# Gate logits of the experts as a transposed tile of four rows, and the set-up of attention 1 and 2 moved

### Which function is being tuned?

```python
h = _modulate(_ln(x), sh_msa, sc_msa)
qkv = (h @ w_qkv + b_qkv).reshape(B, N, 3, nh, hd).transpose(2, 0, 3, 1, 4)
q, k, v = (qkv[0], qkv[1], qkv[2])
attn = jax.nn.softmax(jnp.einsum('bhqd,bhkd->bhqk', q, k) * hd ** (-0.5), axis=-1)
o = jnp.einsum('bhqk,bhkd->bhqd', attn, v).transpose(0, 2, 1, 3).reshape(B, N, C)
x = x + g_msa[:, None, :] * (o @ w_proj + b_proj)
xf = _modulate(_ln(x), sh_mlp, sc_mlp).reshape(-1, C)
gate_logits = xf @ w_gate
topk_logits, topk_idx = jax.lax.top_k(gate_logits, TOP_K)
gates = jax.nn.softmax(topk_logits, axis=-1)
cw = jnp.sum(jax.nn.one_hot(topk_idx, NUM_EXPERTS, dtype=xf.dtype) * gates[..., None], axis=1)
hmid = jax.nn.gelu(jnp.einsum('tc,ech->eth', xf, w1) + b1[:, None, :], approximate=True)
eo = jnp.einsum('eth,ehc->etc', hmid, w2) + b2[:, None, :]
moe = jnp.einsum('te,etc->tc', cw, eo).reshape(B, N, C)
return x + g_mlp[:, None, :] * moe
```

### What was edited?

In the experts the logits are computed as four split products into one tile of four rows by 512 tokens, from hi and lo, with the gate's weights as stationary operand; ScalarE copies the tile, and four products with an identity turn it back to tokens by experts. The split copies of the gate's weights are made ahead of the stage's first step, from w_main and from four small loads. In attention 1 and 2 the block of set-up is gone: VectorE keeps the small fills, GpSimd blanks stack and va, and pick is made once, in the adapter, by GpSimd. Two tiles of the adapter now lie in a part of another.

```diff
@@ -99,6 +99,7 @@
         phalf = sb("phalf", [P, 1])
         zero = sb("zero", [P, 1])
         gain = sb("gain", [P, 4])
+        pick = sb("pick", [P, H, T], BF16)
         gate_all = sb("gate_all", [P, 2, B, D])
 
         consts_in = sem("consts_in")
@@ -188,8 +189,8 @@
                 adac = early_t[:, 2600:2600 + 4 * D].rearrange("p (x n) -> p x n", x=2)
                 tail_rep = early_t[:, 3200:3712].rearrange("p (x s k f) -> p x s k f", x=2, s=2, f=32)
                 araw = ey[:, :, :].rearrange("p q j -> p (q j)").rearrange("p (x n) -> p x n", x=2)
-                x2 = tsb("x2", [P, PAIRS, R])
-                xx2i = tsb("xx2i", [P, PAIRS, R])
+                x2 = early_t[:, 3072:4096].rearrange("p (q j) -> p q j", j=R)
+                xx2i = early_t[:, 2048:3072].rearrange("p (q j) -> p q j", j=R)
 
                 pt_in, sign_in, cond_in, skew_in, ada_in, x_in = (tsem(k) for k in "pt_in sign_in cond_in skew_in ada_in x_in".split())
                 th_done, sil_done, sct_done, sc_done = (tsem(k) for k in "th_done sil_done sct_done sc_done".split())
@@ -280,7 +281,11 @@
                         pool.wait_ge(stacked, 3)
                         for j, scale in enumerate((1 / 24, 1 / 120, 2.0)):
                             nc.gpsimd.tensor_scalar(i2_half[:, j, :], i2[:, :], scale, None, ALU.mult).then_inc(stacked, 1)
-                        pool.wait_ge(stacked, 6)
+                        nc.gpsimd.memset(pick[:, :, :], 0.0).then_inc(stacked, 1)
+                        for n, r in enumerate(range(0, P, 32)):
+                            pool.wait_ge(stacked, 7 + n)
+                            nc.gpsimd.tensor_copy(pick[r:r + H, :, :], ident[r:r + H, r:r + H].unsqueeze(2).to_broadcast([H, H, T])).then_inc(stacked, 1)
+                        pool.wait_ge(stacked, 11)
                         pool.wait_ge(rep_set, 3)
                         pool.wait_ge(ada_ev, 2)
                         for x in range(2):
@@ -975,7 +980,7 @@
 
         names = ("hn_done ht_mm ht_done qkv_mm qkv_done square_done ssum_done rq_done qkn_done high_done va_done rest_done "
                  "midp_done low_done hi_done lo_done qs_mm qs_done ks_mm ks_done s_mm max_done neg_done q2_mm q2_done st_mm exp_done "
-                 "pv_mm ot_done back_mm rsum_done at_done at_mm at_ev proj_mm upd_done x_new stat_done aggr_done var_new rstd_new ms_done set_done ng_mm ng_done ln_done newt_done").split()
+                 "pv_mm ot_done back_mm rsum_done at_done at_mm at_ev proj_mm upd_done x_new stat_done aggr_done var_new rstd_new ms_done set_done blank ng_mm ng_done ln_done newt_done").split()
         S = {k: sem("a_" + k) for k in names}
 
 
@@ -1007,7 +1012,6 @@
                 rmax = tsb("rmax", [P, H])
                 neg = tsb("neg", [P, 4, 32], BF16)
                 neg_t = tsb("neg_t", [P, 2, T], BF16)
-                pick = tsb("pick", [P, H, T], BF16)
                 pt = tsb("pt", [P, 2, H, T])
                 ot = tsb("ot", [P, 4, T])
                 rsum = tsb("rsum", [P, H])
@@ -1050,28 +1054,6 @@
                             step(i * 4 + first + v, (first + v) % 4)
                     for b in range(first + 4 * rounds, B + 1 - G):
                         step(b, b % 4)
-
-                with nc.Block() as block:
-                    @block.vector
-                    def _(dve):
-                        nc.vector.memset(hn_st[:, :, :, :], 0.0).then_inc(S["set_done"], 1)
-                        nc.vector.memset(at1[:, :], 1.0).then_inc(S["set_done"], 1)
-                        nc.vector.memset(va[:, :, :, :], 0.0).then_inc(S["set_done"], 1)
-                        nc.vector.memset(stack[:, :, :, :, :], 0.0).then_inc(S["set_done"], 1)
-                        nc.vector.memset(neg[:, :, :], 0.0).then_inc(S["set_done"], 1)
-                        nc.vector.memset(pick[:, :, :], 0.0).then_inc(S["set_done"], 1)
-                        if rms:
-                            for s in range(2):
-                                nc.vector.tensor_scalar(gq[:, s * H:(s + 1) * H], gain[:, 2 + s:3 + s].to_broadcast([P, H]), DH ** 0.5, None, ALU.mult).then_inc(S["set_done"], 1)
-                            nc.vector.memset(guess[:, 0:1], -0.5 * math.log(2.0) * (257 - 127 + 0.043)).then_inc(S["set_done"], 1)
-                            nc.vector.memset(guess[:, 1:2], 1.5).then_inc(S["set_done"], 1)
-                        set_before = 0 if rms else 12
-                        dve.wait_ge(S["set_done"], set_before + 6)
-                        nc.vector.memset(va[:, :, :, DH:DH + 1], 1.0).then_inc(S["set_done"], 1)
-                        for r in range(0, P, 32):
-                            mm = nc.vector.tensor_copy(pick[r:r + H, :, :], ident[r:r + H, r:r + H].unsqueeze(2).to_broadcast([H, H, T]))
-                        mm.then_inc(S["set_done"], 1)
-                        dve.wait_ge(S["set_done"], 12 if rms else 20)
 
                 with nc.Block() as block:
                     @block.sync
@@ -1302,6 +1284,11 @@
                         def w_of(v):
                             return (v + F) % 2
 
+                        nc.gpsimd.memset(stack[:, :, :, :, :], 0.0).then_inc(S["blank"], 1)
+                        nc.gpsimd.memset(va[:, :, :, 0:DH], 0.0).then_inc(S["blank"], 1)
+                        nc.gpsimd.memset(va[:, :, :, DH + 1:32], 0.0).then_inc(S["blank"], 1)
+                        nc.gpsimd.memset(va[:, :, :, DH:DH + 1], 1.0).then_inc(S["blank"], 1)
+                        pool.wait_ge(S["blank"], 4 * l)
                         drive(nc.gpsimd, step)
                         pool.wait_ge(S["rstd_new"], base + B)
 
@@ -1373,13 +1360,22 @@
                                 dve.wait_ge(S["aggr_done"], n + G + 1)
                                 variance(dve, rms, aggr[:, u], b + G, S["var_new"], S["ms_done"], b + G)
 
+                        nc.vector.memset(hn_st[:, :, :, :], 0.0).then_inc(S["set_done"], 1)
+                        nc.vector.memset(at1[:, :], 1.0).then_inc(S["set_done"], 1)
+                        nc.vector.memset(neg[:, :, :], 0.0).then_inc(S["set_done"], 1)
+                        if rms:
+                            for s in range(2):
+                                nc.vector.tensor_scalar(gq[:, s * H:(s + 1) * H], gain[:, 2 + s:3 + s].to_broadcast([P, H]), DH ** 0.5, None, ALU.mult).then_inc(S["set_done"], 1)
+                            nc.vector.memset(guess[:, 0:1], -0.5 * math.log(2.0) * (257 - 127 + 0.043)).then_inc(S["set_done"], 1)
+                            nc.vector.memset(guess[:, 1:2], 1.5).then_inc(S["set_done"], 1)
+                        dve.wait_ge(S["set_done"], 7 if rms else 10)
                         drive(nc.vector, step)
                         dve.wait_ge(S["var_new"], base + B)
 
 
         names = "set hn_done h_mm h_done hi_done lo_done fc1_mm gelu_done fc2_mm upd_done x_new ".split()
         plain_sems = {k: sem("m_" + k) for k in names + "stat_done aggr_done var_new rstd_new sq_done ms_done".split()}
-        moe_sems = {k: sem("e_" + k) for k in names + "lg_mm lg_done route exp_done sel_done wts_done gated stored bias_term bias_sum".split()}
+        moe_sems = {k: sem("e_" + k) for k in names + "lg_mm lg_done route exp_done sel_done wts_done gated stored bias_term bias_sum lgt_mm lgt_done g_set g_in".split()}
 
         def mlp(l):
             experts = E if l == 2 else 1
@@ -1744,6 +1740,12 @@
                 wts = tsb("wts", [P, 2, G, E])
                 tops = tsb("tops", [P, G])
                 below = tsb("below", [P, E, E])
+                lgt = tsb("lgt", [E, G * T])
+                g_raw = tsb("g_raw", [P, E])
+                g_hi = tsb("g_hi", [P, E], F32R)
+                g_lo = tsb("g_lo", [P, E], F32R)
+                g_st = tsb("g_st", [P, E], F32R)
+                odd = tsb("odd", [P, 1])
                 b_h0, b_h1, b_lg = bank[0], bank[1], bank[1]
                 b_fc1 = [bank[2], bank[3]]
                 b_fc2 = [[bank[4], bank[5]], [bank[6], bank[7]]]
@@ -1807,18 +1809,28 @@
                             if products:
                                 fc1(1)
                             if front:
+                                w = 1 - u
                                 pe.wait_ge(S["set"], 1)
+                                pe.wait_ge(S["lo_done"], 2 * n + 4)
                                 pe.wait_ge(S["h_done"], n * 2 * G + 4 * G)
-                                for s in range(G):
-                                    nc.tensor.matmul(b_lg[:, s * E:(s + 1) * E], h[:, 0, s * T:(s + 1) * T], w_main[l][:, off_gate:off2], start=True, stop=False)
-                                    mm = nc.tensor.matmul(b_lg[:, s * E:(s + 1) * E], h[0:DT + 1, 1, s * T:(s + 1) * T], w_tail[l][0:DT + 1, off_gate:off2], start=False, stop=True)
-                                mm.then_inc(S["lg_mm"], 1)
+                                dst = b_lg[0:E, :]
```

(32 more changed lines are left out.)

### What did one profiled run look like?

The page is one execution under the profiler, slowest core; times in us unless marked ns, Lnnn a source line. Parts: engine busy times, 40 slices in busy tenths (PEclk is TensorE's granted clock), DMA queues, the critical chain, the costliest instruction groups (busy, mean ns, idle before and its releaser), DMA issues. The chain is left out here.

```text
span 1625.7 us, 37859 instructions
## 1 busy us (share of the span) xinstructions
PE 1371.7 (84%) x13177; PEld 1079.3 (66%) x13177; DVE 1119.9 (69%) x3181; ACT 768.4 (47%) x1751; POOL 652.4 (40%) x1001
## 2 busy tenths in 40 slices
PE   6797688888867956988887795899998799999998
PEld 3675376677656844666665684677776588888777
DVE  5786799999957956898986675588886533233322
ACT  2364222222212316988885232789987333333331
POOL 0256244444432316777773231345443322222220
PEclk9988899999997975999999797699999899999999
DMA  3700211111111010000000101000000000000000
GB/s 117 246 2 29 92 14 18 16 17 18 16 19 59 1 51 9 2 1 0 0 2 2 59 0 59 2 2 0 0 1 3 0 8 8 4 4 8 8 8 15
DMA packets 88367, 37.37 MB, mean 23 GB/s; under 512 B 71215, under 2 KB 84595, under 8 KB 87223
## 3 DMA queue, kind: packets, MB, share of 16 engines
q1 hardware_dynamic: 87334, 33.51, 8.0%
q10 hardware_dynamic: 930, 2.50, 0.4%
HBM read 30.65 MB, written 5.35 MB: 22 GB/s over the span
## 5 line engine op out<-in xcount | busy, mean ns | idle before, releaser
L1316 DVE TENSOR_REDUCE a_rmax<-bank 128x8 f32<-128x1024 f32 x128 | 156.5, 1223 | 29.8 <-PE bank L1090 26.7
L807 POOL TENSOR_TENSOR h_pv_prod<-h_pv_prod,h_v 128x1728 f32<-128x1728 f32 x32 | 111.3, 3477 | 157.6 <-ACT h_pv_prod L874 157.6
L843 PE MATMUL bank<-h_pv_prod,ident 128*128 128x160 f32 x1024 | 149.9, 306 | 2.2 <-POOL h_pv_prod L807 2.2
L843 PEld LDWEIGHTS bank<-h_pv_prod,ident 128*128 128x128 f32 x1024 | 144.9, 195 | 4.1 <-DVE h_out L952 2.7
L1798 PE MATMUL bank<-w_main,m_hid 128*128 128x144 f32 x1024 | 147.3, 299 | 0.0
L1844 ACT ACTIVATE m_hid<-bank 128x512 f32<-128x512 f32 x144 | 85.5, 598 | 123.5 <-PE bank L1783 123.4
L1196 ACT ACTIVATE a_pt<-bank 128x512 f32<-128x512 f32 x256 | 136.5, 581 | 7.4 <-PE bank L1101 6.5
L1798 PEld LDWEIGHTS bank<-w_main,m_hid 128*128 128x128 f32 x1024 | 133.5, 195 | 9.7 <-issue 0.8
L1904 DVE SCALAR_TENSOR_TENSOR m_upd<-bank,m_wts,m_upd 128x144 f32<-128x144 f32 x96 | 30.8, 363 | 133.4 <-PE bank L1798 133.4
L1297 POOL TENSOR_TENSOR a_stack<-a_rest,a_stack 128x144 bf16<-128x144 f32 x128 | 57.4, 471 | 98.7 <-ACT a_stack L1247 98.7
L1546 ACT ACTIVATE m_hid<-bank 128x512 f32<-128x512 f32 (+1 forms) x80 | 47.7, 597 | 98.7 <-PE bank L1458 98.7
(11 more groups left out here) (390 smaller groups left out, 3904.3 us busy)
## 6 DMA issues: line engine op xcount, KB each, us to landing
gate_all<-gates_dram SPq DMA_DIRECT2D x6, 2304.0 KB, 8.5
x_all<-in_x SPq DMA_DIRECT2D x1, 2304.0 KB, 9.7
turned<-h_out SPq DMA_DIRECT2D x32, 72.0 KB, 5.7
h_y<-turned SPq DMA_DIRECT2D x32, 72.0 KB, 1.9
out<-x_all SPq DMA_DIRECT2D x8, 288.0 KB, 2.4
gate_all<-in_skew SPq DMA_DIRECT2D x1, 2048.0 KB
x_all<-in_ada SPq DMA_DIRECT2D x1, 1296.0 KB
w_main<-in_main ACTq DMA_DIRECT2D x1, 1226.0 KB
```

The costliest lines, as they stand in the source:

```text
L807: return eng.tensor_tensor(pv_prod[:, u, k, :, 0:DH], pv_prod[:, u, k, :, DH].unsqueeze(3).to_broadcast([P, n, H, DH]), vv[:, u, k.start * ...
L843: mm = nc.tensor.matmul(b_sum[w][:, 0:H * (DH + 1)], ident[:, :], pv_prod[:, w, k, :, :].rearrange("p h d -> p (h d)"), start=(k == 0), st ...
L1316: nc.vector.tensor_reduce(rmax[:, 8 * half:8 * half + 8].rearrange("p (j c) -> p c j", c=2), s_pair, AX.X, ALU.max).then_inc(S["max_done"], 1)
```

### What were the times without the change?

| | |
|---|---|
| median of 3 runs | 1626.68 us (1621.21 to 1626.74) |
| profiled execution | 1627.51 us, span 1625.7 us |
| PE (TensorE) busy | 1371.7 us, 84% |
| DVE (VectorE) busy | 1119.9 us, 69% |
| ACT (ScalarE) busy | 768.4 us, 47% |
| POOL (GpSimd) busy | 652.4 us, 40% |
| attention 1 begins (set-up), first hn | 591.39 us, 602.74 us |
| attention 2 begins (set-up), first hn | 997.20 us, 1008.54 us |
| experts begin (set-up), first hn | 1267.47 us, 1268.19 us |
| PE busy from 1310 to 1600 us | 285.72 us of 290 |

### Did it help?

New time over old: 1.0222, so slower.

The kernel after takes 1661.22 us (median of 4 runs, 1658.90 to 1665.76) against 1626.71 us for the kernel before (median of 4 runs, 1621.21 to 1628.07): ratio 1.0222, with a 95% interval of 1.0190 to 1.0254. The profiled execution has a span of 1664.0 us against 1625.7, 38.3 us more.

| stage | before | after | difference |
|---|---|---|---|
| start to the set-up of attention 1 | 591.39 | 593.24 | +1.9 |
| attention 1 and mlp 1 | 405.8 | 396.6 | -9.3 |
| attention 2 | 270.3 | 261.9 | -8.4 |
| experts | 358.2 | 412.3 | +54.1 |

What follows compares the result with a forecast made beforehand. TensorE was taken to bound the kernel in the experts, hardly idling in a step. Terms: 1626.7 + 37 (experts' pauses and beginning) + 8 (clock) - 17 (set-up) = about 1655 us, range 1638 to 1674.

Steps and rivals of the forecast that it cites:

- the main cause: Experts: the new logits read hi and lo, ready only after GpSimd's second subtraction, so TensorE stands still about 4.3 us per step.
- the clock's term: Experts: TensorE's granted clock may fall in some pauses, some 3 us more for each such step; +8 us in all.
- The pause and what stands behind it: Experts, before fc2: idle time plus products, transposes and copies delay fc2 about 4.5 us in each of seven steps, +31 us.
- The beginning of the experts: Step before the seven, without overlap of subtractions and old logits, +3 us; tiny loads and copies ahead of first hn, +3.
- The set-up: Attention 1 and 2: hn about 10 us earlier, GpSimd's blanking delays its first subtraction; about 8.5 us gained each, -17 us.
- The rival on the other side: Experts: later pipeline stages make up the pause, only the set-up counts, about 1608 us; chance of faster 0.05.

### Why was the prediction right on the total, and what it mis-sized?

The time was forecast at 1655 us, slower by 28 us, in a range of 1638 to 1674; it came out at 1661.22 us. The direction and the main cause were right; the clock's term was less than half of what it is, and the mechanism of one smaller term was missed. That the total came within 7 us is in part luck: the kernel before had falls of the clock of its own, worth some 6.5 us, which nobody had counted.

**The main cause.** The new logits (the gate's scores of the four experts) read hi and lo, the rounded part of the activations h and its rest. ScalarE and GpSimd make them only behind the last GELU of fc1, the experts' first layer; the old logits read h itself, which had been ready for 3 us. TensorE, the engine that bounds the experts, waits for GpSimd in each of seven steps: 4.35 us between the end of fc1 and the first product of the logits. With fc2, the second layer, of two experts put between fc1 and the logits, and nothing else changed, the kernel took 1609.03 us instead of 1661.22. This one edit removes both the pause and the fall of the clock behind it. The 54.1 us that the experts lost are, by the two traces, 44.5 between fc1 and fc2, 6.1 at the beginning of the stage, 1.7 in its first fc1 and 1.8 in the fc2 behind the logits.

| us, from the end of fc1 to fc2, in seven steps | sum | of it, TensorE idle ahead of the logits |
|---|---|---|
| kernel before | 22.5 | 0 |
| kernel after | 67.0 | 30.5 |
| pause filled with unused products | 55.1 | 1.9 |
| fc2 ahead of the logits (there: end of fc2 to fc1) | 22.8 | 0 |

**The pause and what stands behind it** (forecast: 4.5 us in each of seven steps, 31 us; 4.3 of it idle time). This held. The idle time was 4.35 us. The kernel with the pause filled, at full clock there, needs 8.00 us from fc1 to fc2 where the kernel before needs 3.25, which is 4.75 us a step; against the kernel without the pause it is 33.6 us in all, of which 3.3 belong to two falls of the clock that were left. The new form itself is hardly dearer than the old one: four products of 512 columns, eight small ones and two short waits take 3.3 us with the transposes, as sixteen narrow products and the transposes did.

**The beginning of the experts** (forecast: 3 us for a first step without overlap, 3 us for small loads and weight copies). From the start of the stage to the first product of fc1 it was 13.3 us before and 19.4 after, so 6.1 us. That held as a sum.

**The clock** (forecast: 8 us, because it might fall in some steps). This is the step that missed. Some 3 us for one fall was right; the number of falls was not. The clock fell at all seven pauses, and at all seven of the kernel with the new logits alone, and came back within the logits or in the middle of fc2. With unused products in the pause the kernel took 1642.60 us instead of 1661.22, so filling the pauses gave back 18.6 us (17.3 by the length of the experts' stage in the two traces), with two falls left. By the lengths in the kernel after, all seven falls cost 19.5 us: 11.9 more between fc1 and fc2 than with the pause filled, and 7.6 in fc2, which takes 10.48 us at full clock; that is 2.8 us a fall. The forecast had seen the granted clock fall in a stretch without a matmul ahead of the experts, and counted two or three falls. The Trainium skill says, on the page "TensorE: Matmul & The Clock Gate", section "HAM oscillation — how this bites in real kernels", that a kernel which waits between short bursts of products can lose its clock again behind every wait; the trace agrees, with seven falls in seven pauses and a granted clock of 0.50 from 1295 to 1301 us, behind the first of them, though here the work between two pauses, 20 to 41 us, was no short burst. The clock has a second side here: the kernel before had 13.7 us at half clock in four of its steps, behind or in its logits and transposes, which made fc2 and transposes there some 6.5 us longer. Against the kernel before, the clock therefore adds some 13 us and not 19.5, which brought the total nearer to the forecast than its term for the clock deserved. With fc2 ahead of the new logits there was none at all in the same steps. This was not forecast either. It roughly offsets the 6.1 us at the beginning of the stage, and still the kernel with fc2 ahead only equals the one with the moved set-up and the old logits: 1609.03 against 1607.95 us. So the new logits gain nothing in the better place; the gain over the kernel before is that of the set-up.

**The set-up** (forecast: 8.5 us gained in each of the two attentions, 17 us). The size held: with the moved set-up alone the kernel took 1607.95 us against 1623.78, 15.8 us less. The reason given for the part that is lost was wrong. I expected GpSimd to come late to its own first subtraction, because it blanks two tiles first. In fact GpSimd's first subtraction followed ScalarE's copy by 0.15 us in both attentions (0.08 before), and VectorE was held ahead of it: an operation on 16 columns that took 0.13 us before took 3.0 us, and ended together with GpSimd's blanking of stack; the first hn (the normalized input) of attention 2 took 3.25 us instead of 0.34. The Trainium skill says, on the page "SBUF — State Buffer", section "SBUF: two separate sides", that VectorE in its two-port modes and GpSimd share one pair of ports of SBUF, which whoever comes first holds for the whole instruction. The trace agrees: the held operations go from SBUF to SBUF, and each ends within 0.12 us of the end of GpSimd's instruction. Where VectorE came first, in attention 1 of the kernel with the moved set-up alone, its hn took 0.56 and 0.33 us and GpSimd's fill behind it 1.39 us instead of 1.26. VectorE's memsets beside the same instruction were not held (0.27 us for 256 columns, as before). No run here took the blanking away, and no row shows the mode that VectorE's operations ran in, so this part rests on the traces alone.

**The rival on the other side**, that later stages of the pipeline make up for the pause (1608 us), fell: TensorE was busy for 285.72 of 290 us in the steps before, so there was no slack that could take a pause, and the kernel took 1661.22 us.

### What carries over to other kernels?

Before a product is given other operands, ask when those are ready at the place where it stands in the order of the engine that bounds the stage, not only what it costs: here the same instructions cost 50 us or nothing, by whether they stood ahead of or behind 10 us of independent work. A pause on TensorE is to be priced twice, once as idle time and once for the clock behind it: here some 30 and 20 us. Read first, too, what the old form costs: here the old logits and transposes took 3.25 us a step and the new ones 3.3 us in their better place, so there was nothing to gain. When work is moved off one engine to free it, look whether the engine that takes it shares something with the one it was taken from.

### What did the runs show of the hardware?

- Seven pauses of about 4.35 us, each behind more than 14 us of dense matmuls at full clock, all brought TensorE's granted clock from 1.0 to 0.5, and products of 512 columns then started up to 0.43 us apart instead of 0.23. Covered up to 0.27 us with unused products, the same place kept its full clock, with a fall behind it in two of seven steps; adding 126 matmuls made the kernel 18.6 us faster.
- Behind or in sixteen products of four columns and the transposes, with loads of 128 columns between them, there were stretches at half clock in four of seven steps (three of seven with the moved set-up alone), although TensorE did not wait. With four products of 512 columns and eight narrow ones there were two in seven where they stood behind the unused products, and none where they stood behind fc2. What brings these falls is not shown.
- GpSimd's blanking of 4096 columns of bf16 took 3.51 us, and held VectorE's TENSOR_SCALAR from SBUF, but not its MEMSET, to the end. In float32, 1408 columns took 1.27 us: in these two the time went by the number of elements, about 0.9 ns each, and not by their bytes.
